# Sliding-window attention: row scores kept for the maximum, a second turned set made for the exponential

## The edit

Heads become the outer loop: a step still makes row scores of two heads for one query tile, but these serve only the maximum. The maxima of four heads over all four tiles (eight steps) are transposed together, split into a rounded part and a remainder, and sent by DMA into two further rows under the stacked queries. Eleven steps behind the row scores, TensorE makes the scores again, turned: keys as rows, two or three query tiles as columns, with the maxima subtracted in the product; the band mask is added by a bfloat16 product with the identity ahead of it. ScalarE takes the exponential straight from PSUM into the operand of the V product. The transposes of probabilities and their copies are gone. The V products run over 256 or 384 columns, in two visits per four heads. The pieces of the other work are dealt to other steps, and the induced-set stage starts at another step. The core of the diff (row maxima go through `maxima`, their transposed split through `low`):

```diff
-        ITEMS, PAIRS, QUAD, PT, HALVES, LAG_V = LAYERS * B, NT * H // 2, 4, 6, 6, 4
-        PR = 3 * HALVES
+        ITEMS, PAIRS, QUAD, QUADS = LAYERS * B, NT * H // 2, 4, H // 4
+        PT, GROUP, LAG_T = 12, 2 * NT, 11
+        ROWS_M, ROWS_T = 3 * DH + 1, 3 * DH + 3
...
-        QUERY_TILES = (1, 0, 3, 2)
         scores, turned, dense, obank = seam.scores, seam.turned, seam.dense, seam.obank
 
-        A_XT, A_QK, A_QG, A_SG, A_V, A_PGT, A_OG, B_OG1 = 0, (1, 2, 3, 4), 5, 6, (9, 10), 12, 23, 1
-        C_OT, C_O, C_STAT, C_X1, C_UP, C_DOWN = 5, (7, 8), 9, 12, range(13, 19), range(19, 23)
-        TILE_O, TILE_ROWS = 8, 9
-        F_NORM, F_FINISH = 2, 3
-        STEPS = range(-PAIRS, ITEMS * PAIRS + PAIRS + 6)
-
-        loads_in = {(k, layer): ph.sem(f"{k}_in{layer}") for k in ("query", "proj", "ffn") for layer in range(LAYERS)}
-        ident_in, consts_in = ph.sem("ident_in"), ph.sem("consts_in")
-        consts_set, ones_in = ph.sem("consts_set"), ph.sem("ones_in")
+        TILE_ORDER = (0, 1, 3, 2)
+        A_PAD, A_XT, A_QK, A_QG, A_SG, A_NORM = -19, -19, (-18, -17, -16, -15), -13, -10, -9
+        A_STACK, A_V, A_V0, A_GLOB, A_PGT = -12, (-5, -4), -3, -2, -1
+        B_OG, B_OG1, XB = 16, 17, 18
+        LOWER, PV, OUT_T, OUT_ROWS = 8, (16, 20), 21, 22
+        C_OT, C_O, C_STAT, C_NORM, C_X1 = 39, (41, 42), 43, 45, 46
+        C_UP, C_DOWN = range(47, 53), range(58, 62)
+        F_STAT, F_NORM, F_FINISH = 63, 65, 66
+        STEPS = range(A_XT, (ITEMS - 1) * PAIRS + F_FINISH + 1)
...
+            def band_mask(u):
+                _, _, t, _ = turned_pair(u)
+                sides = slice(1 if t == 0 else 0, 1 if t == NT - 1 else 2)
+                banks = [turned.claim(pe, ("t", u, e)) for e in range(2)]
+                for bank in banks:
+                    at = bank[:, P:2 * P] if t == 0 else bank[:, 0:P] if t == NT - 1 else \
+                        bank[:, 0:4 * P].rearrange("p (s two q) -> p s (two q)", s=2, two=2)[:, :, 0:P]
+                    mask = bandT[:, sides, :] if 0 < t < NT - 1 else bandT[:, sides.start, :]
+                    pe.matmul(at, identb[:, :], mask, start=True, stop=False, skip_group_check=True)
+                return banks
+
+            def turned_scores(u, banks):
+                n, q, t, cc = turned_pair(u)
+                j, c = n % 2, 2 * q + cc
+                if u % (2 * NT) == 0:
+                    quad = u // (2 * NT)
+                    pe.wait_ge(low_in[quad % 2], 16 * 4 * (quad // 2 + 1))
+                bl = blocks(t)
+                for e, bank in enumerate(banks):
+                    mm = pe.matmul(bank[:, 0:len(bl) * P],
+                                   stack(k_st[j], 2 * c + e, ROWS_T)[:, 2 + t * P:2 + t * P + P],
+                                   stack(q_st[j], 2 * c + e, ROWS_T)[:, bl[0] * P:bl[0] * P + len(bl) * P],
+                                   start=False, stop=True, skip_group_check=True)
+                    turned.filled(mm, ("t", u, e))
+
+            def values(quad, part):
+                n, q = divmod(quad, QUADS)
+                if part == 0 and quad:
+                    pe.wait_ge(o_free, quad)
+                for t in (2 * part, 2 * part + 1):
+                    bl = blocks(t)
+                    u = quad * 2 * NT + 2 * t
+                    for cc in range(2):
+                        for e in range(2):
+                            turned.wait_copied(pe, ("t", u + cc, e))
+                    for h4 in range(QUAD):
+                        mm = pe.matmul(obank[32 * h4:32 * h4 + W17, bl[0] * P:bl[0] * P + len(bl) * P],
+                                       v[n % 2][:, t, QUAD * q + h4, :],
+                                       probT[slot(u + h4 // 2, h4 % 2)][:, 0:len(bl) * P],
+                                       start=(t == 0), stop=(t == NT - 1), skip_group_check=True)
+                mm.then_inc(pv_done, 1)
...
+                quad = quad_at(g, OUT_ROWS)
+                if quad is not None:
+                    pe.wait_ge(o_free, quad + 1)
+                    bank = dense.claim(pe, ("rows", quad))
+                    for t in range(NT):
+                        mm = pe.transpose(bank[:, t * P:t * P + P], oT[:, quad % 2, t * P:t * P + P], ident[:, :])
+                    dense.filled(mm, ("rows", quad))
+                if g == LAG_T:
+                    pe.wait_ge(bandT_in, 32)
+                    pe.wait_ge(kones_in, 128)
+                if has_pair(g - LAG_T):
+                    tbanks = band_mask(g - LAG_T)
                 if has_pair(g):
-                    _, i, h0 = pair(g)
+                    n, c, i = row_pair(g)
                     j = n % 2
-                    if p == 0:
+                    if g % PAIRS == 0:
                         pe.wait_ge(ones_in, 64)
                         pe.wait_ge(kb_in[j], 32 * (n // 2 + 1))
                         for par in range(2):
@@ -500,94 +590,59 @@
                         pe.wait_ge(kglob, 4 * (n + 1))
                     banks = [scores.claim(pe, ("s", g, e)) for e in range(2)]
                     for e, bank in enumerate(banks):
-                        mm = pe.matmul(bank[:, 0:width(i)], stack(q_st[j], h0 + e)[:, i * P:i * P + P],
-                                       stack(k_st[j], h0 + e)[:, first_key(i):first_key(i) + width(i)],
+                        mm = pe.matmul(bank[:, 0:width(i)], stack(q_st[j], 2 * c + e, ROWS_M)[:, i * P:i * P + P],
+                                       stack(k_st[j], 2 * c + e, ROWS_M)[:, first_key(i):first_key(i) + width(i)],
                                        start=True, stop=True)
                         scores.filled(mm, ("s", g, e))
...
-                gq = g - LAG_V
-                if g % 2 == 0 and has_pair(gq):
-                    nq, i, h0 = pair(gq)
-                    tq = gq // (H // 2)
-                    for gp in (gq, gq + 1):
-                        for e in range(2):
-                            turned.wait_copied(pe, ("t", gp, e))
-                    if h0 == 0 and tq:
-                        pe.wait_ge(o_free, tq)
-                    bl = blocks(i)
-                    c = h0 // QUAD * P
-                    for jb, t in enumerate(bl):
-                        for e in range(QUAD):
-                            mm = pe.matmul(obank[32 * e:32 * e + W17, c:c + P], v[nq % 2][:, t, h0 + e, :],
-                                           probT[(2 * gq + e) % PT][:, jb * P:jb * P + P],
-                                           start=(jb == 0), stop=(jb == len(bl) - 1), skip_group_check=True)
-                    if h0 + QUAD == H:
-                        mm.then_inc(o_full, 1)
-                if is_item(n + 1):
-                    before(n + 1, p)
-                if is_item(n) and p == B_OG1:
-                    dense.wait_copied(pe, ("og", n))
-                    bank = dense.claim(pe, ("og1", n))
-                    dense.filled(pe.matmul(bank[0:1, 0:D], ones12[:, :], ogm, start=True, stop=True), ("og1", n))
-                if is_item(n - 1):
-                    after(n - 1, p)
-                if has_pair(g - 1):
-                    _, i, _ = pair(g - 1)
-                    at = 2 if left(i) else 0
+                if has_pair(g - LAG_T):
+                    turned_scores(g - LAG_T, tbanks)
+                quad = quad_at(g, LOWER)
+                if quad is not None:
                     for e in range(2):
-                        hg = 2 * (g - 1) + e
-                        bank = turned.claim(pe, ("t", g - 1, e))
-                        pe.wait_ge(expd, hg + 1)
-                        for jb in range(len(blocks(i))):
-                            mm = pe.transpose(bank[:, jb * P:jb * P + P],
-                                              prob[:, hg % PR, at + jb * P:at + jb * P + P], ident[:, :])
-                        turned.filled(mm, ("t", g - 1, e))
-                tq = tile_of(g, TILE_ROWS)
-                if tq is not None:
-                    pe.wait_ge(o_free, tq + 1)
-                    bank = dense.claim(pe, ("rows", tq))
-                    for c in range(H // 4):
-                        mm = pe.transpose(bank[:, c * P:c * P + P], oT[:, tq % 2, c * P:c * P + P], ident[:, :])
-                    dense.filled(mm, ("rows", tq))
+                        scores.wait_copied(pe, ("s", g - 1, e))
+                    bank = dense.claim(pe, ("m", quad))
+                    dense.filled(pe.transpose(bank[0:4 * NT, 0:P], negmax[:, quad % 2, :], ident[:, :]), ("m", quad))
+                for part in range(2):
+                    quad = quad_at(g, PV[part])
+                    if quad is not None:
+                        values(quad, part)
...
+            def lower(quad):
+
+                n, q = divmod(quad, QUADS)
+                dense.wait_copied(sp, ("m", quad))
+                for par in range(2):
+                    for part in range(2):
+                        row = 64 * par + ROWS_M + part
```

(144 more changed lines are left out.)

445 lines of the change are left out of this document (235 added, 210 removed).

## What the kernel has to compute

```python
            sb = jnp.einsum('bhnqd,bhnkd->bhnqk', qb, kb)
...
            sg = jnp.einsum('bhsd,bhgd->bhsg', q, kg)
            probs = jax.nn.softmax(jnp.concatenate([sg, sb_flat], axis=-1), axis=-1)
            pg = probs[..., :ng]
            pb = probs[..., ng:].reshape(b, H, nb, w, 3 * w)
            out = jnp.einsum('bhnqk,bhnkd->bhnqd', pb, vb).reshape(b, H, s, dh)
            out = out + jnp.einsum('bhsg,bhgd->bhsd', pg, vg)
...
            x = _ln(x + a, g1[l], beta1[l])
            h = jax.nn.relu(x @ W1[l].T + b1[l]) @ W2[l].T + b2[l]
            x = _ln(x + h, g2[l], beta2[l])
```

## Baseline

| | before |
|---|---|
| median of 3 runs | 2280.73 us (2278.41 to 2287.09) |
| span of the profiled execution | 2279.8 us |
| TensorE busy | 2002.3 us, 88% |
| VectorE busy | 1394.6 us, 61% |
| ScalarE busy | 1165.1 us, 51% |
| GpSimd busy | 759.0 us, 33% |

### Its profile

How to read it: one execution, slowest core, us unless ns; L and a number is a source line. 1 busy time by engine, 2 the same in 40 slices (tenths; PEclk the granted TensorE clock), 3 DMA queues, 4 the chain that set the end, 5 groups by cost and what they waited for, 6 DMA issues and landing times. The chain is left out here.

```text
span 2279.8 us, 44280 instructions
## 1 busy us (share of the span) xinstructions
PE 2002.3 (88%) x14601; PEld 1446.8 (63%) x14601; DVE 1394.6 (61%) x4684; ACT 1165.1 (51%) x2412; POOL 759.0 (33%) x958
## 2 busy tenths in 40 slices
PE   6899999999999999999998877888876359999986
PEld 4466666665666666666666645656555259999973
DVE  2465656556655655565566645777766637767757
ACT  2576666566666665666656324555644223333334
POOL 0021222222121212221223221234666735555556
PEclk8799999999999999999999786898767679999995
DMA  7541343044313422342250124432321277777654
GB/s 171 81 72 29 43 70 66 22 56 71 60 26 57 95 51 31 62 71 44 29 88 11 34 63 88 93 85 52 77 54 40 84 252 233 226 235 225 199 157 131
DMA packets 114997, 207.05 MB, mean 91 GB/s; under 512 B 23316, under 2 KB 47766, under 8 KB 114248
## 3 DMA queue, kind: packets, MB, share of 16 engines
q1 hardware_dynamic: 101640, 182.97, 36.3%
q0 software_dynamic: 10176, 17.09, 2.2%
q10 hardware_dynamic: 2960, 4.16, 0.6%
HBM read 147.53 MB, written 64.66 MB: 93 GB/s over the span
## 5 line engine op out<-in xcount | busy, mean ns | idle before, releaser
L746 ACT ACTIVATE tower_prob<-tower_prob,tower_negmax 128x386 f32<-128x386 f32 (+1 forms) x768 | 390.4, 556 | 307.7 <-DVE tower_negmax L957 307.0
L957 DVE CUSTOM_DVE_ANT_0 tower_prob<-seam_sbank,tower_band 128x386 f32<-128x386 f32 (+1 forms) x768 | 346.3, 488 | 133.8 <-PE seam_sbank L503 128.8
L541 PEld LDWEIGHTS seam_tbank<-sh_ident,tower_prob 128*128 128x128 f32 x1920 | 227.4, 142 | 131.4 <-issue 81.7
L541 PE MATMUL seam_tbank<-sh_ident,tower_prob 128*128 128x128 f32 x1920 | 283.8, 278 | 23.6 <-DVE seam_probT L982 21.3
L802 ACT ACTIVATE seam_probT<-seam_tbank 128x384 f32<-128x384 f32 (+1 forms) x576 | 227.9, 430 | 124.1 <-PE seam_tbank L541 121.8
L2197 POOL DMA_INDIRECT scratch_yt<-experts_y,experts_rows x190 | 185.8, 978 | 182.3 <-DVE experts_y L2339 149.8
L480 PE MATMUL seam_dbank<-tower_oxT,tower_w 96*128 96x512 f32 x384 | 191.5, 623 | 11.8 <-ACT tower_oxT L791 11.8
L503 PE MATMUL seam_sbank<-seam_k_st,seam_q_st 49*128 49x386 f32 (+1 forms) x768 | 161.0, 413 | 28.2 <-POOL seam_k_st L697 14.0
L2292 ACT ACTIVATE experts_hid<-experts_hbank,experts_w 128x256 f32<-128x256 f32 x190 | 79.9, 471 | 206.6 <-PE experts_hbank L2243 206.6
L2255 PE MATMUL experts_ybank<-experts_w,experts_hid 128*128 128x128 f32 x1520 | 185.1, 275 | 0.0
L2243 PE MATMUL experts_hbank<-experts_zT,experts_w 128*128 128x256 f32 x760 | 183.5, 385 | 1.6 <-ACT experts_zT L2279 1.6
(11 more groups left out here) (329 smaller groups left out, 3516.4 us busy)
## 6 DMA issues: line engine op xcount, KB each, us to landing
experts_w<-ew SPq DMA_DIRECT2D x95, 578.0 KB, 4.2
scratch_qk<-seam_qk SPq DMA_DIRECT2D x64, 384.0 KB, 3.9
seam_q_st<-scratch_qk SPq DMA_DIRECT2D x96, 192.0 KB, 8.1
seam_k_st<-scratch_qk SPq DMA_DIRECT2D x96, 192.0 KB, 12.0
experts_rows<-scratch_zs SPq DMA_DIRECT2D x95, 132.0 KB
scratch_kq<-seam_qk SPq DMA_DIRECT2D x8, 1024.0 KB, 4.4
experts_res<-scratch_yt SPq DMA_DIRECT2D x8, 1024.0 KB, 6.8
seam_q_st<-scratch_kq SPq DMA_DIRECT2D x48, 128.0 KB, 4.4
```

Of the source, the lines that this page charges most:

```text
L541: mm = pe.transpose(bank[:, jb * P:jb * P + P], prob[:, hg % PR, at + jb * P:at + jb * P + P], ident[:, :])
L746: act.activation(prob[:, hg % PR, 0:width(i)], prob[:, hg % PR, 0:width(i)], ACT.Exp, bias=negmax[:, hg % PR:hg % PR + 1], scale=-1.0).the ...
L957: scores.copied(dve.tensor_tensor_reduce(prob[:, hg % PR, 0:width(i)], bank[:, 0:width(i)], band[:, BAND_AT[i]:BAND_AT[i] + width(i)], sca ...
```

## A guess before measuring

The prediction took TensorE as the tower's bound: transposes removed and faster V products, less added scores, masks and maxima transposes, net 45 us; less 15 us given back at the end leaves 30 us, so 2250 us, range 2170 to 2330 us.

## On the chip

The kernel now needs 2.6% less time.

| | before | after |
|---|---|---|
| median | 2283.91 us (4 runs) | 2225.22 us (2218.41 to 2235.66, 4 runs) |
| ratio | | 0.9743, 95% interval 0.9705 to 0.9781 |
| span of the profiled execution | 2279.8 us | 2216.6 us |
| first product of row scores | 64.4 us | 70.2 us |
| last product of row scores | 1280.6 us | 1174.0 us |

What follows compares the result with a forecast made beforehand.

Steps and rivals of the forecast that it cites:

- what bounds the tower: In the tower TensorE, busy 383.36 of 400 us, is the bound; work taken off ScalarE and VectorE is worth little by itself.
- the net of TensorE's products: Tower products removed less those added: a net 24 to 60 us off TensorE, taken as 45 us.
- groups overlap at their ends: On TensorE, overlap at group ends shrinks the removed and the added work alike; net taken as 45 us.
- the masks: On TensorE, 1152 added mask blocks cost an estimated 61 us, with 15 to 30 us for switches of weights.
- the turned scores: A second pair of score products per step on TensorE, priced like row scores: 64.0 + 74.2 us, scaled 160 us added.
- the wide V products: V products on TensorE keep their columns but at the 512-wide product's rate take 117 us instead of 142.
- switches of weights: Changing TensorE's weights for the mask blocks adds 15 to 30 us to their estimated 61 us.
- turning the maxima: On TensorE, 48 added transposes of the row maxima cost 7 us.
- what comes back at the end: At the tower's end the next stage's part starts 13 steps later, at up to 3 us, partly overlapped: about 15 us lost.
- the danger that did not come: TensorE waits 2 us at each of 48 groups for maxima: 96 us back, about 2345 us; slower overall had chance 0.32.

## Afterwards

### Why the prediction was right in its direction and short in its size

The prediction was 2250 us with a range of 2170 to 2330 us, faster; measured 2225.22 us, ratio 0.9743. The time lies in the range and on the forecast side, but two terms of the sum were far off and partly cancelled, which is luck: 45 us off TensorE where the steps gave 112.4 us, and 15 us given back where the start and the end gave back 51.1 us (5.8 us at the start, which the prediction put at nothing, and 45.3 us).

**The main cause.** In the changed kernel TensorE sets the tower's steps, at full granted clock, and its own busy time per step fell from 3.085 to 2.810 us (765.14 us in 248 steps, 775.47 us in 276 steps, 200 to 1000 us), while its idle time fell from 0.141 to 0.089 us. From the first to the last row scores a step takes 2.882 us and not 3.175 us, 112.4 us over 383 steps. Two runs on the changed kernel carry this. With two unused transposes per step put back on TensorE alone, its busy time rose by 0.217 us a step and the kernel took 2278.48 us, ratio to before 0.9965: nearly all of the net gain was gone. With about the old load put back on ScalarE and VectorE alone, in work that nothing waits for, it took 2247.43 us, ratio 0.9836: TensorE's busy time per step stayed at 2.816 us and only the idle time went back, to 0.136 us.

**Right in part: what bounds the tower.** The prediction said that TensorE is the bound, so that its own sum counts and work taken off ScalarE and VectorE is worth little by itself. That relief is worth about 21 us, the smaller part, and in the changed kernel work added to TensorE alone is paid for. But in the kernel before, the sum alone did not count: with more than half of the transposes left out it became no faster (2301.69 us, one run, against 2289.87 us).

**Wrong in size: the net of TensorE's products.** The prediction netted the busy times of groups and assumed that groups overlap at their ends in the removed and the added work alike. They do not. (Its terms add up to 48 to 63 us off TensorE, which it took down to 45 for this overlap.) By busy times per step, 200 to 1000 us, the old attention products sum to 1.52 us (transposes 0.73, row scores 0.42, V 0.37) and the new ones to 1.41 us (masks 0.33, row scores 0.42, turned scores 0.31, V 0.32, maxima 0.03): 0.11 us a step, 42 us, close to the 45 us predicted. TensorE's busy time itself fell by 0.275 us a step. The difference is overlap: mask, row scores and turned scores follow one another, and from each to the next start it is 0.21 to 0.32 us, though each is busy 0.28 to 0.44 us. From their first start to the start of what follows they take 0.64 us (two blocks a head) and 0.88 us (three), where transposes and row scores took 0.84 and 1.12 us. The Trainium skill (Perfetto Trace Analysis, Identifying the Most-Contended Engine) says that the busy share of matmuls is not a good measure of how close a kernel is to roofline, because pipelined instructions look smaller in the trace. How far these kernels are from a roofline no run here shows; what misled here were sums by group, in which products look longer than their place in the step.

**Wrong: the prices of the masks, the turned scores and the wide V products.** The products that add the band mask were priced at 76 to 91 us, of which 15 to 30 for switches of weights, a term that no run shows by itself; their rows show 130.9 us busy. The turned scores were priced like row scores, at 160 us, and show 125.6 us; turning the maxima was to cost 7 us and shows 13.8. That the sum by groups still comes to 42 us against 45 is in part luck, as the first two errors nearly cancel. A run without the masks was only 31 to 37 us faster (2194.32 us, one run), since busy time fell by 0.154 us a step and idle time grew from 0.089 to 0.161 us. The V products were to save 25 us by their width; cut back to blocks of 128 columns, the kernel took 2231.1 us, ratio 0.9744 against 0.9743, and a step held 2.820 us of TensorE against 2.810. The width is worth no time that the runs resolve.

**Wrong in size: what comes back at the end.** The first steps of the next stage run inside the tower's last steps and start 13 steps later; the prediction gave back 15 us for that and for nothing else at the end. From the last row scores to the experts' first product it takes 611.8 us where it took 566.5 us. The later start of the next stage's first steps, made alone in the kernel before, lengthened this by 16.5 us, saved 10.6 us ahead of it and made the kernel 1.0037 times as long. In the runs on the changed kernel that lengthened or shortened the full steps, the end stayed at 611 to 617 us, so it does not hang on the length of the full steps. That the other 29 us come from the layout of the end (turned scores eleven steps behind, the last item's pieces fifteen steps later) is argued from the order of the steps and was not tried.

**Right: the danger that did not come.** The way to slower was 2 us of waiting at each of the 48 groups for the maxima's DMA. In 800 us of full steps TensorE waited for it twice, 1.2 us in all.

**What the runs add.** That TensorE is the path does not mean that any cut on it pays. In the kernel before, leaving out 1136 of the 1920 transposes gave 2301.69 us against 2289.87 us (one run): idle time rose from 34.9 to 59.3 us in 800 us, the granted clock fell from 1.00 to about 0.92, the other products took some 0.21 us a step longer, and the steps stayed as long as they were. The changed kernel cut TensorE's time and its idle time together and kept the clock at 1.00. That its looser chain (exponentials straight into the V operand, row scores eleven steps ahead of the turned ones) is what keeps the gaps small is argued from the waits, where the 15.0 us on the copies of the turned blocks are gone; with ScalarE and VectorE loaded about as before, the gaps were 0.136 us a step and the clock still 1.00.

### What to carry to other kernels

Price short products on a busy TensorE by the time from one start to the next in the timeline, among the neighbours that they will really have, and not by the busy sums of their groups. Here the step with mask, row scores and turned scores came out 0.20 us (two blocks a head) and 0.24 us (three) shorter by its starts than the one with transposes and row scores; the sums of the groups gave 0.11, and TensorE's busy time fell by 0.275 us. The neighbours count on both sides: the masks took 0.26 us by their starts, and leaving them out saved 0.154 us, as the products ahead then held TensorE 0.09 us longer. Before cutting TensorE's work, see whether the evictions behind it can keep up: in the kernel before, the cut came back as gaps and as products at a lower clock. Add up the start and the end of a deeper pipeline in steps of their own: the end took 45 us more here, close to half of what the shorter steps brought.

### What the runs showed of the hardware

With 59.3 us of idle TensorE in 800 us the granted clock averaged about 0.92 in one kernel (transposes left out); with 45.6 us (masks left out) and 37 us (ScalarE and VectorE loaded) it was 0.99 to 1.00 in others. In the first, six products that take 1.66 us at a granted clock of 1.00 took 2.68 us where it averaged 0.59, right behind gaps of 1.03 and 0.60 us.

From 100 to 200 us the granted clock of the changed kernel was 0.77, where the kernel before had 1.00; up to 120 us, with the row scores running alone at first, TensorE waited 6.9 us for VectorE's maxima (1.8 us before). At 200 us both kernels had made 94 row-score products.

A product's cost depended on its neighbours: two transposes took 0.31 us from start to start ahead of row scores (the kernel before with transposes left out) and 0.22 us ahead of the mask (the changed kernel with two transposes added), and the same four products of 1.98 us were followed by row scores after 1.91 us and by the mask after 1.82 us (the changed kernel without and with its masks). The weights of the row scores load in 183 ns, those of the mask in 98 ns. The Trainium skill (TensorE: Matmul & The Clock Gate, Back-to-back issue gap) says that the spacing of products in a stream is set by the weight loads and the products together; these spacings agree with that, 0.09 us more ahead of weights that load 85 ns longer. It is not the whole of it: two row-score products of 258 columns took 0.32 us ahead of products whose weights load in 189 ns, and 0.22 us ahead of turned scores, whose weights load in 187 ns. What makes that difference no run here shows.
